# Six fields per block on TensorE, and one field of six tiles loaded row by row

**Profile.** The page is one execution under the profiler, slowest core; times in us unless marked ns, Lnnn a source line. Parts: engine busy times, 40 slices in busy tenths (PEclk is TensorE's granted clock), DMA queues, the critical chain, the costliest instruction groups (busy, mean ns, idle before and its releaser), DMA issues.

```text
span 623.8 us, 4905 instructions
## 1 busy us (share of the span) xinstructions
PE 448.4 (72%) x1758; PEld 354.2 (57%) x1758; DVE 323.8 (52%) x305; ACT 216.8 (35%) x341; POOL 289.4 (46%) x310
## 2 busy tenths in 40 slices
PE   5822122996895949696795949596887879499846
PEld 4611101784784828585674828485776758277522
DVE  6550000890873639383673548382856379266451
ACT  7740000452443425234243425143443444132112
POOL 6777774037073654727173645637272726500000
PEclk9965555798796979889796969889796959599955
DMA  7422221042021511232021411242123302100000
GB/s 188 129 23 13 14 13 9 9 121 23 11 21 8 134 10 17 22 119 24 12 23 18 123 11 19 19 120 22 13 21 105 29 5 12 10 1 1 0 1 0
DMA packets 16897, 22.98 MB, mean 37 GB/s; under 512 B 6084, under 2 KB 15958, under 8 KB 15961
## 3 DMA queue, kind: packets, MB, share of 16 engines
q0 software_dynamic: 9600, 5.09, 14.7%
q1 hardware_dynamic: 7272, 17.58, 8.5%
HBM read 22.60 MB, written 0.04 MB: 36 GB/s over the span
## 4 chain that ended last, share of the span: by engine, by line
PE 72%; issue 25%; DVE 2%; ACT 1%; DMA 0%
PE cand L591 33%; PE cand L592 33%; PE bank_b L615 1%; PE bank_b L622 1%; PE cand L622 1%; PE cand L615 1%; PE bank_b L604 1%; PE bank_b L629 0%; PE bank_b L601 0%; PE bank_b L630 0%; DMA idx_raw<-sparse 0%; DVE pick_sums L355 0%; DVE sums L368 0%; DVE picks L348 0%; DVE pick_sums L360 0%
## 5 line engine op out<-in xcount | busy, mean ns | idle before, releaser
L274 POOL DMA_INDIRECT rows<-table,row_idx x300 | 288.4, 961 | 250.2 <-DVE sums L368 147.4
L591 PE MATMUL cand<-high,gates 128*128 128x462 f32 x812 | 331.7, 408 | 70.5 <-issue 69.9
L592 PE MATMUL cand<-low,gates 128*128 128x462 f32 x812 | 327.9, 404 | 72.0 <-issue 72.0
L591 PEld LDWEIGHTS cand<-high,gates 128*128 128x128 f32 x812 | 168.5, 207 | 111.2 <-issue 93.2
L592 PEld LDWEIGHTS cand<-low,gates 128*128 128x128 f32 x812 | 168.0, 207 | 110.5 <-issue 92.3
L343 DVE TENSOR_TENSOR masked<-cand,mask 128x924 f32<-128x924 f32 x58 | 64.7, 1115 | 267.9 <-remote 234.7
L456 ACT CAST bank_a<-codes 128x512 f32<-128x512 f16 x28 | 16.5, 590 | 278.9 <-DVE gates L323 273.6
L348 DVE TENSOR_REDUCE picks<-masked 128x66 f32<-128x924 f32 x58 | 109.8, 1894 | 2.0
L470 ACT ACTIVATE gates<-distance,one 128x512 fp32r<-128x512 bf16 x116 | 77.0, 710 | 52.0 <-remote 52.0
L462 ACT ACTIVATE distance<-codes,minus_key 128x512 bf16<-128x512 f16 x112 | 74.1, 710 | 0.0
L323 DVE TENSOR_SCALAR gates<-bank_a,key_of 128x512 fp32r<-128x512 f32 x87 | 59.8, 740 | 0.0
(11 more groups left out here) (79 smaller groups left out, 93.4 us busy)
## 6 DMA issues: line engine op xcount, KB each, us to landing
stage<-tabs SPq DMA_DIRECT2D x7, 1617.0 KB
rows<-table,row_idx POOLq DMA_INDIRECT x300
codes<-codes_dram SPq DMA_DIRECT2D x28, 128.0 KB
stage<-tabs SPq DMA_DIRECT2D x7, 231.0 KB, 3.6
idx_raw<-sparse SPq DMA_DIRECT2D x1, 208.0 KB, 2.5
w_sb<-w2t SPq DMA_DIRECT2D x1, 128.0 KB
xT<-dense_rows SPq DMA_DIRECT2D x1, 120.0 KB
w_sb<-w1x SPq DMA_DIRECT2D x1, 80.0 KB
```

Source lines behind the costliest of these rows:

```text
L274: pool.indirect_dma_start(out=rows[t % RING][:, g * W:(g + 1) * W], out_offset=None, in_=table[:, :], in_offset=bass.IndirectOffsetOnAxis( ...
L591: nc.tensor.matmul(to, gate, high[f % 2][:, k, :], start=(k == 0), stop=False)
L592: last = nc.tensor.matmul(to, gate, low[f % 2][:, k, :], start=False, stop=(k == CHUNKS - 1))
```

**Timings so far.**

| | us |
|---|---|
| median of 3 runs | 631.0 |
| lowest, highest | 621.1, 632.4 |
| the profiled execution's time | 625.64 |
| span of its records | 623.8 |
| TensorE matmul busy | 448.4 (72%) |
| TensorE weight load busy | 354.2 (57%) |
| VectorE busy | 323.8 (52%) |
| GpSimd busy | 289.4 (46%) |
| ScalarE busy | 216.8 (35%) |

**Reference program.**

```python
sp_emb = emb_tables[fidx, sp_input]                 # [2048, 26, 32]
lin_vals = lin_tables[fidx, sp_input, 0]            # [2048, 26]
lin_output = ds_input @ lin_w.T + lin_b + jnp.sum(lin_vals, axis=1, keepdims=True)
s = jnp.sum(sp_emb, axis=1)
bi_pooled = 0.5 * (s * s - jnp.sum(sp_emb * sp_emb, axis=1))
x = jnp.concatenate([bi_pooled, ds_input], axis=1)
h = relu(x @ w1.T + b1)                             # 256
h = relu(h @ w2.T + b2)                             # 128
out = sigmoid(h @ fw.T + fb + lin_output)
```

**Modification.** All blocks now have six fields on TensorE (24 jobs), and 20 fields of every tile come by rows. In the tiles 2, 4, 7, 9, 12 and 14 the last of these 20 fields is loaded by 128 single-row DMAs that SyncE issues, with the row's number read into a register, 32 registers at a time; GpSimd gathers the other 19. The code and table loads move to ScalarE's queue. The tiles' sums are spread over the jobs by a formula (14 tiles over 24 jobs, the last two behind the jobs), and the dense layers of block 2 now also run behind the last job. y has a column for each part of the output, so that the sigmoid no longer waits for a store.

```diff
-    PEF = [MMF - 1, MMF - 1, MMF - 1, MMF]
+    PEF = [MMF] * BLOCKS
     GF = [F - PEF[t // TB] for t in range(TILES)]
+    BY_ROW = [2, 4, 7, 9, 12, 14]
+    PF = [GF[t] - (t in BY_ROW) for t in range(TILES)]
...
+    RR = R + len(BY_ROW)
+    REGS = 32
+    BASE = R - R % 32
...
-    TILE_AT = {2 * t + 2: t for t in range(12)}
-    TILE_AT[26], TILE_AT[27], TILE_AT[28] = 12, 13, 14
+    PACED = TILES - 2
+    TILE_AT = {-(-(t + 1) * NJ // PACED) - 1: t for t in range(PACED)}
...
+    def rows_until(t):
+        return 16 * P * sum(u in BY_ROW for u in range(t % RING, t + 1, RING))
...
-    HIDDEN = {LAST_OF[m] + 2: m for m in range(BLOCKS - 1)}
+    HIDDEN = {LAST_OF[m] + 2: m for m in range(BLOCKS) if LAST_OF[m] + 2 < NJ}
+    SHOWN = len(HIDDEN)
...
         @block.sync
-            sp.wait_ge(codes_out, 16)
...
+            sp.wait_ge(one_idx_made, 1)
+            for n, t in enumerate(BY_ROW):
+                if t >= RING:
+                    sp.wait_ge(reduced, 2 * (t - RING + 1))
+                c = slice(PF[t] * W, GF[t] * W)
+                for p in range(0, P, REGS):
+                    _, at = nc.values_load_multi_w_load_instructions(
+                        one_idx[R + n:R + n + 1, p:p + REGS], engines=[mybir.EngineType.SP], min_val=0,
+                        max_val=F * CATS - 1, skip_runtime_bounds_check_because="one_idx is clamped")
+                    for k in range(REGS):
+                        sp.dma_start(rows[t % RING][p + k:p + k + 1, c], table[bass.DynSlice(at[k], 1), :]
+                                     ).then_inc(one_by_one[t % RING], 16)
...
         @block.gpsimd
-                for g in range(GF[t]):
+                for g in range(PF[t]):
...
         @block.vector
+            nc.vector.tensor_scalar(one_idx[BASE:RR, :], col_raw[BASE:RR, :], (F - 1) * CATS, None,
+                                    ALU.add).then_inc(one_idx_made, 1)
...
                     dve.wait_ge(gathered[t % RING], gathered_until(t))
+                    dve.wait_ge(one_by_one[t % RING], rows_until(t))
                     sum_rows(t, t, 0, GF[t])
             sum_pick_squares(BLOCKS - 1)
+            make_x(SHOWN)
+            dve.wait_ge(gathered[(LAST - 1) % RING], gathered_until(LAST - 1))
+            dve.wait_ge(one_by_one[(LAST - 1) % RING], rows_until(LAST - 1))
+            sum_rows(LAST - 1, LAST - 1, 0, GF[LAST - 1])
             make_x(BLOCKS - 1)
...
         @block.scalar
+            def load_codes(j):
+                f, b = JOBS[j]
+                src = codes_dram[f * TILES + b * TB:f * TILES + (b + 1) * TB, :].rearrange("t p -> (t p)")
+                act.dma_start(codes[j % 3][:, :], src.unsqueeze(0).broadcast_to([P, N])).then_inc(codes_in[j % 3], 16)
+            def load_table(f):
+                act.wait_ge(low_made, casts_until(f - 1, CHUNKS - 1))
+                act.dma_start(stage[:, :], tabs[f, :, :]).then_inc(stage_in, 16)
...
                 if j + 2 < NJ:
                     make_gates(j + 2, FIRST_ACT, ACT_GATES)
+                if j + 5 < NJ:
+                    load_codes(j + 5)
...
+                if j + 1 in FIRST_OF and FIRST_OF.index(j + 1) + 1 < MMF:
+                    load_table(FIRST_OF.index(j + 1) + 1)
                 if j in TILE_AT:
                     square_tile(TILE_AT[j])
...
         @block.tensor
             pe.wait_ge(picked, PAIRS)
+            turn_block(2)
+            layer1(2, 0)
+            layer1(2, 1)
+            layer2(2)
+            layer3(2)
             pe.wait_ge(picks_reduced, 2 * BLOCKS)
...
-    P, M = 128, 8
+    P, M = 128, 6
```

More of the change, by code:

```diff
@@ L73, in build_deep_fm @@
     CASTS = {FIRST_OF[f - 1] + g: (f, g) for f in range(1, MMF) for g in range(PIECES)}
-    TILE_AT = {2 * t + 2: t for t in range(12)}
-    TILE_AT[26], TILE_AT[27], TILE_AT[28] = 12, 13, 14
+    PACED = TILES - 2
+    TILE_AT = {-(-(t + 1) * NJ // PACED) - 1: t for t in range(PACED)}
+    assert len(TILE_AT) == PACED and TILES - 1 not in BY_ROW
     LAST = TILES - 1
@@ L80, in gathered_until @@
     def gathered_until(t):
-        return 16 * sum(GF[u] for u in range(t % RING, t + 1, RING))
+        return 16 * sum(PF[u] for u in range(t % RING, t + 1, RING))
+    def rows_until(t):
+        return 16 * P * sum(u in BY_ROW for u in range(t % RING, t + 1, RING))
     def codes_until(j):
@@ L90, in build_deep_fm @@
     AT = {(0, 3): TURN, (1, 5): L1A, (2, 1): L1B, (2, 6): L2, (3, 4): L3}
-    HIDDEN = {LAST_OF[m] + 2: m for m in range(BLOCKS - 1)}
-    assert len(HIDDEN) == BLOCKS - 1 and max(HIDDEN) == NJ - 1
+    HIDDEN = {LAST_OF[m] + 2: m for m in range(BLOCKS) if LAST_OF[m] + 2 < NJ}
+    SHOWN = len(HIDDEN)
+    assert SHOWN == BLOCKS - 2
     COLS = [slice(0, N)] * 3 + [slice(0, N - P), slice(N - P, N)]
@@ L115, in build_deep_fm @@
         sums = sb("sums", [P, TILES + 1, V])
-        col_raw = sb("col_raw", [R, P], i32)
-        col_wrap = sb("col_wrap", [R, P], i32)
+        col_raw = sb("col_raw", [RR, P], i32)
+        col_wrap = sb("col_wrap", [RR, P], i32)
+        one_idx = sb("one_idx", [RR, P], i32)
         col_hi = sb("col_hi", [R, P], i32)
+        col_chunk = sb("col_chunk", [R, P], i32)
         col_code = sb("col_code", [R, P], fp16)
@@ L154, in build_deep_fm @@
         sum_sq = sb("sum_sq", [2 * E, N])
-        y = sb("y", [1, 2, N])
+        y = sb("y", [1, BLOCKS + 1, N])
         cand = [pb(f"cand{k}", [P, 2, N]) for k in range(CANDS)]
@@ L197, in build_deep_fm @@
         gathered_end = sem("gathered_end")
+        one_idx_made = sem("one_idx_made")
+        one_by_one = [sem(f"one_by_one{k}") for k in range(RING)]
         squared = sem("squared")
@@ L209, in build_deep_fm @@
         y_made = sem("y_made")
-        stored = [sem(f"stored{k}") for k in range(2)]
+        stored = sem("stored")
         block = ctx.enter_context(nc.Block())
@@ L249, in _ @@
                 c = slice(BLOCK[m] * N + COLS[m].start, BLOCK[m] * N + COLS[m].stop)
-                sp.dma_start(out[c, :].rearrange("n o -> o n"), y[:, m % 2, COLS[m]]).then_inc(stored[m % 2], 16)
-            sp.wait_ge(stored[0], 16 * 3)
-            sp.wait_ge(stored[1], 16 * 2)
+                sp.dma_start(out[c, :].rearrange("n o -> o n"), y[:, m, COLS[m]]).then_inc(stored, 16)
+            sp.wait_ge(stored, 16 * (BLOCKS + 1))
         @block.gpsimd
@@ L390, in _ @@
             dve.wait_ge(col_step, 3)
-            nc.vector.tensor_scalar(col_hi[:, :], col_raw[:, :], 7, None, ALU.arith_shift_right).then_inc(col_step, 1)
+            nc.vector.tensor_scalar(col_hi[:, :], col_raw[0:R, :], 7, None, ALU.arith_shift_right).then_inc(col_step, 1)
             nc.vector.tensor_scalar(col_wrap[:, :], col_raw[:, :], P - 1, None, ALU.bitwise_and).then_inc(col_step, 1)
@@ L395, in _ @@
             dve.wait_ge(col_step, 6)
-            nc.vector.tensor_scalar(col_raw[:, :], col_hi[:, :], SHIFT, None, ALU.arith_shift_right).then_inc(col_step, 1)
+            nc.vector.tensor_scalar(col_chunk[:, :], col_hi[:, :], SHIFT, None, ALU.arith_shift_right).then_inc(col_step, 1)
             dve.wait_ge(col_step, 7)
-            nc.vector.scalar_tensor_tensor(col_code[:, :], col_raw[:, :], P, col_wrap[:, :], ALU.mult,
+            nc.vector.scalar_tensor_tensor(col_code[:, :], col_chunk[:, :], P, col_wrap[0:R, :], ALU.mult,
                                            ALU.add).then_inc(col_step, 1)
+            nc.vector.tensor_scalar(one_idx[BASE:RR, :], col_raw[BASE:RR, :], (F - 1) * CATS, None,
+                                    ALU.add).then_inc(one_idx_made, 1)
             dve.wait_ge(made_ids, 4)
@@ L496, in square_tile @@
                 act.wait_ge(gathered[t % RING], gathered_until(t))
+                act.wait_ge(one_by_one[t % RING], rows_until(t))
                 square_rows(t, t, 0, GF[t])
@@ L518, in sigmoid @@
                 act.wait_ge(y_done, m + 1)
-                if m >= 2:
-                    act.wait_ge(stored[m % 2], 16 * (m // 2))
-                nc.scalar.activation(y[:, m % 2, w], YP[m][0:1, w], ACT.Sigmoid).then_inc(y_made, 1)
+                nc.scalar.activation(y[:, m, w], YP[m][0:1, w], ACT.Sigmoid).then_inc(y_made, 1)
+            def load_codes(j):
[5 more added lines that the diff above has]
+                act.dma_start(stage[:, :], tabs[f, :, :]).then_inc(stage_in, 16)
             for c in range(CHUNKS):
@@ L532, in _ @@
                     clip(0, c - DVE_GATES)
+            act.wait_ge(codes_out, 16)
+            for j in range(1, 4):
+                load_codes(j)
+            load_table(1)
             copy_keys(1)
             make_gates(1, 0, ACT_GATES)
+            load_codes(4)
             act.wait_ge(weights_in, 16 * 6)
@@ L563, in _ @@
             square_picks(BLOCKS - 1)
-            for m in (BLOCKS - 1, BLOCKS):
+            for m in range(SHOWN, BLOCKS + 1):
+                if m == BLOCKS - 1:
+                    square_tile(LAST - 1)
                 if m == BLOCKS:
@@ L715 @@
```

(3 more changed lines are left out.)

**Predicted.** The prediction took TensorE's job stream, starved while GpSimd issues gathers, to set the end. Jobs -57, opening gathers +4, later gathers +14 and exposed dense layers +14 gave -25 us: about 603 us from 631, range 572 to 650.

**Effect.** Run time went up by 18.9%.

The changed kernel takes 743.95 us (median of 10 runs, 740.14 to 747.02) against 627.21 us before; the ratio is 1.189 (95% interval 1.185 to 1.193), so it is 117 us slower. The profiled execution has a span of 743.2 us.

A forecast was written before the change was run, and what follows sets the result against it.

The forecast's parts named there:

- at 0.32 us for an issue a tile's 128 rows take 41 us, so it fits twice over: SyncE's queue of 768 row loads: 41 us a tile against 88 us between a slot's release and its sum.
- the 88 us which the prediction allowed: Ring slots: about five jobs of 17.5 us each with stalls between a slot's release and its sum.
- the starvation that the prediction itself read on TensorE: TensorE while GpSimd issues gathers: 4 matmuls in 10 us at 90 us, against 49 with no gather running.
- The rival: SyncE's register loads and address work, starved by gathers: 0.9 us a row, 115 us a tile, about 730 us; slower 0.24.
- the fast case: Whole kernel: SyncE's row queue is in time and the time falls to 603 us; faster by over 2% given 0.60.
- What holds TensorE: TensorE's job stream: it sets the end but is starved for much of the time while GpSimd issues gathers.
- The forecast for the rest: The change with SyncE's rows in time: -57 + 4 + 14 + 14 = -25 us, about 603 us.
- -57 us (five jobs of 11.4 us): TensorE's job stream: five of 29 jobs go, each 56 matmuls or 11.4 us undisturbed.
- +4 and +14 (gathers): GpSimd's gathers, 300 to 314 at about 1.25 us: three in the opening cost 4 us, eleven later at most 14.
- +14 (block 2's layers at the end): Kernel's end: block 2's dense layers, hidden in the last job before, stand open for 14 us, as block 3's chain does.

**Why the prediction was wrong.**

**The main cause.** 768 single-row loads on SyncE became the chain that sets the end. SyncE needs 0.92 us for a row (705.59 us for 768), so a tile's 128 rows take 118 us; VectorE waits for them (115.1 us before four sums), frees the row buffers of the ring late, and the last such tile is complete only at 717 of 743 us. With the row loads alone taken out, and GpSimd gathering those fields, the kernel took 626.49 us, against 743.95 with them and 627.21 before. With the register and address instructions alone taken away and every load kept, it took 649.01 us (one execution). So of the 118 us some 95 went with those instructions; the other 23 remain even when the rows are in time.

**The step that failed: "at 0.32 us for an issue a tile's 128 rows take 41 us, so it fits twice over".** Two things were wrong with it. Undisturbed, a row is not one issue but three instructions and a share of a register load: 62 rows passed in 30 us, 0.48 us each, 62 us for a tile. Even that fits the 88 us which the prediction allowed. But the price was taken from one issue standing alone, which does not show the pace of many in a row, and the starvation that the prediction itself read on TensorE was not applied to SyncE in its sum. Deep in a burst of gathers 7 rows pass in 30 us, 4.2 us each (three instructions, one every 1.4 us); over all bursts a row took 2.0 us. With half as many gathers the same 768 rows took 515.17 us in place of 705.59.

**The rival was the outcome.** The prediction named it: register loads and address work, starved by gathers as TensorE is, 0.9 us for a row, about 730 us. Measured were 0.92 us and 744 us. What failed was its weight, 0.24 for any slower outcome, and a range that ended at 650. Nothing in the trace of before spoke for the fast case: SyncE issued little there, and the only engine that issued many instructions beside gathers, TensorE, was starved.

**What holds TensorE was read rightly, but counted wrongly.** The forecast for the rest was -57 us (five jobs of 11.4 us), +4 and +14 (gathers), +14 (block 2's layers at the end): -25 us. Without rows the kernel was as fast as before, not 25 us faster. Its balance of spans is -57 for the jobs, +48 for TensorE's waits for nothing that the profile shows (141.9 before, 189.6 without rows) and about +11 at the end (from the last job's matmuls, at 590 and 577 us, to the span's end, 624 and 622 us), which gives +2; measured was -2 (623.8 and 622.0 us). So the term that was mis-sized is the gathers': about 48 in place of 18, or of 25 for the 20 gathers that this kernel has more. What that price leaves out is when the gathers run. TensorE works on for a while after a burst begins (in the kernel before, gaps of over 0.9 us between matmuls set in after 14 to 17 us in eleven of the twelve later bursts), so a burst that merges with another loses that time. In the kernel before, with pacing alone changed so that 13 bursts became 7, the time rose from 623.77 to 700.28 us, where 6 x 13 = 78 had been expected, and TensorE's waits rose by 13 us for each burst fewer. The new pacing runs the gathers in 10 bursts in place of 13, which at that rate is 39 us; this is an estimate, since no run changes the pacing of the changed kernel alone.

**What stays open.** Rows that are in time still cost: with three tiles by rows the kernel took 657.94 us and TensorE's waits of that kind were 28 us longer than without rows; with six tiles by rows from fixed places they were 21 us longer. The traces show when this arises, not why: beside SyncE's rows TensorE is held sooner after a burst begins (67 matmuls in a burst of 20 gathers with rows, 95 in one without, in the same kernel), while once it is held it does 11 matmuls in 30 us with rows or without. What GpSimd's gathers withhold from the other sequencers isn't named by any record either. The DMA engines were not full: while TensorE nearly stood still, they were 23 to 25% busy.

The Trainium skill says in "Trainium Kernel Development and Optimization", Key Constraints, that DMAs from SyncE, ScalarE and GpSimd share the same 16 DMA engines and that issuing from several only saves the sequencer's issue time. Here it moved issue time to where it cost far more: GpSimd was spared six gathers, some 7.6 us at 0.965 us each and 0.3 us of issue before it, and the same rows took SyncE 705.59 us.

**What to carry to other kernels.**

Work given to an idle queue is priced by instructions, under the load that runs beside it: count every register and address instruction, and take the rate from a stretch in which the disturber runs, not from a lone issue. If one engine is seen starved with "issue" while another issues gathers, as TensorE was here, price the engine that gets new work as starved too; SyncE was. A mean "us per gather" hides the order: where an engine runs on for a while after a burst begins, as TensorE did here, many short bursts cost less than a few long ones, so pacing is a term of the sum of its own.

**What the runs showed of the hardware.**

- While GpSimd issued indirect DMAs back to back, SyncE came to start one instruction every 1.4 us, each lasting 0.7 us, whatever it was (a move took 29 ns without gathers); TensorE did 4 or 5 matmuls in 10 us in place of 50. For SyncE this lasted until 5 us after the last gather of a burst (387.5 and 392.5 us).
- TensorE ran on at full rate for 14 to 17 us before that set in, in the kernel before; each burst that was merged away cost 13 us (219.8 against 141.9 us of waits for six bursts fewer).
- Two engines held at once did not share a pace: from 62 to 92 us TensorE did 11 matmuls with SyncE's 22 row instructions beside it, and 11 without them.
- Half as many gathers, each of two rows, cost GpSimd hardly more apiece (991 against 965 ns) and shortened the whole kernel from 743.95 to 553.48 us (one execution), less than before the change; the second row of a pair was not one that was asked for, so this is a time and no usable kernel.
- TensorE's granted clock was 0.50 (the lower of its two levels, 1.2 GHz) in the stretches in which it was starved, and 1.00 where it ran freely.
